# A context similarity moved from its own stage into the attention pipeline ahead of it

## The chip, the cores and the metric

The kernel runs as one program on the 8 cores of one Trainium2 chip. Each core has TensorE (PE), VectorE (DVE), ScalarE (ACT), GpSimd (POOL) and SyncE (SP, which issues the DMAs). Every engine runs its own list of instructions in order, and semaphores are all that ties the lists together. The metric is the device time of the slowest core in microseconds, as a median over runs.

## What is computed

A decoder of two layers over x of shape 2 x 2048 x 512. Layer 0 is a normalised attention, a cross attention over 77 context rows and a quantised feed-forward. Layer 1 is an attention with a memory that is carried from segment to segment (16 heads, segments of 64), then the context layer, then a mixture of 8 experts. The change concerns the second attention and the context layer:

```python
x = x + _L1_attn_ref(_layernorm(x), ...)           # segments in sequence, M and z carried
h = _layernorm(x)                                  # encoder_hc below; ctx has 77 rows
Sim = (h @ w1)[:, :, None] + (ctx @ w2)[:, None, :] + einsum('bid,bjd->bij', h * w3, ctx) + b_sim
A = softmax(Sim, axis=2); hq_hat = einsum('bij,bjd->bid', A, ctx)
Batt = softmax(max(Sim, axis=2), axis=1)           # over all 2048 rows of a batch
hc_bar = einsum('bi,bid->bd', Batt, h)             # one weighted mean per batch
x = x + concat([h, hq_hat, h * hq_hat, h * hc_bar]) @ W_qv + b_qv
x = x + experts(...)
```

Every row of a batch is needed for the row maximum and for the weighted mean; the rest of the context layer is needed only for the rows that a core owns.

## The kernel before

Four cores share a batch element. Each core computes layer 0 and the second attention for all 16 tiles of 128 rows of its batch element (so that no core has to wait for another), and from the context layer on it goes on with 4 tiles of its own and 2 of the 8 experts. Matrix products in float precision are made of three bf16 products (high x high, low x high, high x low); "high" is ACT's cast to bf16, "low" is DVE's or POOL's subtraction of it.

`l1_attention` is a software pipeline. `run_stages` gives each engine a list of (lag, stage): in turn i a stage works on tile i - lag, and the order of the list is the engine's order within the turn. PE's order in a turn (L1700) is turn_sk, read_memory(0), turn_a, queries, turn_probs, sum_update(0), turn_xn, keys, attend, read_memory(1), values, out_projection, sum_update(1), local_scores. DVE's (L1457) is shift (row maximum and subtraction of the scores), read_memory(0), low_a, remember(0), sigma_q, low_xn, statistics, combine, read_memory(1), sigma_k, residual, remember(1), and in four turns low_inner. The memory makes the turns depend on each other: read_memory needs the remember before it, sum_update needs DVE's from_memory (L1403), and remember needs sum_update. POOL does the scale of the layernorm and then `choose` (L1314, L1316), which adds a tile of x, times 0 or 1, into the core's own tiles. `once`, `each` and `finish` bind a stage to the first tile, the first four and the last.

The stage ends with a barrier of all engines. `l1_context_and_ffn` then runs a second pipeline over N = 20 tiles, the 4 own ones first and then all 16 of the batch: statistics, normalise, turn_xn (L2242), high_xn, low_xn, similarity (L2260, L2263) and tops (L1976, the negated row maximum); in their midst, every 5 turns, the own tiles' probabilities, context means (L2320), product and projection (L2333 and L2337), and at the head of it common_row (L2269, the constant row of the similarity), context_w1 (L2276) and inner_bias (L2285). When all maxima are there come the weights of the mean: the peak over all rows, the exponentials, weighted_sums (L2295), mean (L2304), and from these the weights w0 + w3 * mean (`mean_weights`, L2016, L2007) that project (L2345) needs. Then follow the inner projection and the experts.

## Time and profile before

| what | us |
|---|---|
| median of 3 runs | 1132.49 |
| time of the profiled execution | 1132.79 |
| its span, slowest core | 1131.0 |
| spans of the 8 cores | 1124.1 to 1131.0 |
| second attention, first statistics to last choice | 576.8 to 899.5 |
| context stage, first statistics to first project | 900.5 to 991.8 |

PE is busy 986.8 us (87% of the span), DVE 767.3, ACT 648.2 and POOL 363.0, at a mean granted PE clock of 0.948 of full speed on this core. A busy share is a mean over stages of different limits; what a change in one stage is worth has to be read from that stage. In the rows further down, a line number is one of the listing above, a time is counted from the start of the span, and a bracket at the end of a row is idle time of the engine before it and who ended it.

### The profile page before, as it was taken

Reading aid. Unit: us, or ns where it says so; the run is one execution under the profiler, and the core shown is the slowest. Engines: PE = TensorE matmul, PEld = TensorE weight load, DVE = VectorE, ACT = ScalarE, POOL = GpSimd, SP = SyncE. Lnnn points to the kernel's source line nnn. Section 1 sums busy time; section 2 is a strip of 40 time slices with the busy share of each in tenths; the row PEclk is TensorE's granted clock in tenths of the full one; section 3 lists DMA queues with packets and bytes.
Section 4 is the critical chain, followed back from the end, with each engine's and each line's share of the span. In section 5 each row is a group of like instructions: output and inputs, shape, how many; then the busy total and the mean of one; then the engine's idle time right before and its main releaser. Section 6 shows DMA issues by size and latency. Waiting matters only on the chain. (4 is left out here: it accounts for less than half of the span.)

```text
span 1131.0 us, 24967 instructions; the slowest of 8 cores (1124.1 to 1131.0 us)
## 1 busy us (share of the span) xinstructions
PE 986.8 (87%) x9652; PEld 663.5 (59%) x9722; DVE 767.3 (68%) x1553; ACT 648.2 (57%) x1422; POOL 363.0 (32%) x637
## 2 busy tenths in 40 slices
PE   3999976899989848988869999999999688799996
PEld 1454434566656514444447778777777455467885
DVE  4435425589999646889737888898888645476653
ACT  3234227777666638988947666666564144227763
POOL 2433422113334126788721031212122235332000
PEclk9999997899999989989989999999999869889999
DMA  8400800000000050000020000100000051003551
GB/s 261 154 2 30 268 0 2 1 2 1 1 2 2 2 196 1 1 1 1 1 81 2 2 2 3 39 3 2 3 2 2 23 190 38 1 2 130 187 164 43
DMA packets 13454, 52.24 MB, mean 46 GB/s; under 512 B 2635, under 2 KB 2891, under 8 KB 10008
## 3 DMA queue, kind: packets, MB, share of 16 engines
q1 hardware_dynamic: 12904, 47.49, 12.6%
q10 hardware_dynamic: 432, 3.15, 0.9%
q8 instruction: 78, 1.28, 0.5%
q14 instruction: 40, 0.33, 0.1%
HBM read 49.58 MB, written 1.05 MB: 45 GB/s over the span
## 5 line engine op out<-in xcount | busy, mean ns | idle before, releaser
L643 ACT ACTIVATE x_probs<-x_banks,x_ntop 128x77 f32<-128x77 f32 x256 | 79.1, 334 | 22.2 <-DVE x_ntop L525 22.2
L1300 POOL TENSOR_TENSOR a_rs<-a_mv,all_eps 128x1 f32<-128x1 f32 x16 | 3.0, 190 | 197.7 <-DVE a_mv L1349 197.7
L1115 PE MATMUL f_banks<-store_store,f_qhT 128*128 128x512 bf16 x248 | 59.0, 388 | 2.7 <-DVE all_x L1026 1.5
L1105 PE MATMUL f_banks<-store_first,f_qxT 128*128 128x512 bf16 x125 | 40.8, 409 | 22.6 <-ACT f_qxT L1041 22.5
L2084 DVE TENSOR_TENSOR store_store<-store_store 128x1024 bf16<-128x1024 f32 x30 | 37.2, 1241 | 28.0 <-ACT store_store L2134 27.9
L643 ACT ACTIVATION_READ_ACCUMULATOR x_probs<-x_banks,x_ntop 128x1 f32 x256 | 55.1, 215 | 0.0
L990 DVE SCALAR_TENSOR_TENSOR f_hid<-f_banks,store_scale,f_b 128x512 f32<-128x512 f32 x64 | 45.4, 745 | 13.3 <-DMA f_b<-in_b_f 8.3
L1637 PE MATMUL a_banks<-a_xh,store_wh 128*128 128x128 bf16 x512 | 50.5, 222 | 3.2 <-ACT a_v L1529 1.8
L2389 PE MATMUL l_banks<-all_x,store_store 128*128 128x256 bf16 x384 | 48.4, 277 | 4.2 <-DVE all_x L2112 3.2
L1637 PE MATMUL a_banks<-a_xl,store_wh 128*128 128x128 bf16 x512 | 50.4, 222 | 0.0
L1637 PE MATMUL a_banks<-a_xh,store_wl 128*128 128x128 bf16 x512 | 50.3, 222 | 0.0
L346 PE MATMUL a_banks<-a_wh,a_xl 128*128 128x512 bf16 x191 | 50.0, 385 | 0.0
L346 PE MATMUL a_banks<-a_wh,a_xh 128*128 128x512 bf16 x186 | 49.4, 385 | 0.4
L346 PE MATMUL a_banks<-a_wl,a_xh 128*128 128x512 bf16 x187 | 49.1, 382 | 0.3
L997 DVE TENSOR_REDUCE f_ah<-f_hid 128x1 f32<-128x2048 f32 x16 | 36.6, 2285 | 16.1 <-ACT f_hid L1053 15.8
L663 ACT COPY x_pT<-x_banks 77x512 f32<-77x512 f32 x64 | 35.1, 584 | 20.4 <-PE x_banks L744 20.4
L471 POOL TENSOR_TENSOR x_var_eps<-x_mv,all_eps 128x1 f32<-128x1 f32 x16 | 3.0, 189 | 134.8 <-DVE x_mv L503 134.8
L1115 PEld LDWEIGHTS f_banks<-store_store,f_qhT 128*128 128x128 bf16 x256 | 25.3, 99 | 33.6 <-issue 3.1
L733 PE MATMUL x_banks<-l_keys,x_qT 128*128 128x308 f32 x128 | 44.9, 439 | 0.0
L235 DVE TENSOR_SCALAR l_q_hat<-a_banks,a_rnorm 128x512 f32<-128x512 f32 x16 | 12.0, 751 | 48.1 <-POOL a_rnorm L206 48.1
L1053 ACT ACTIVATE f_hid<-f_hid 128x2048 f32<-128x2048 f32 x16 | 30.6, 1910 | 22.9 <-DVE f_hid L990 22.9
L2389 PEld LDWEIGHTS l_banks<-all_x,store_store 128*128 128x128 bf16 x384 | 37.7, 99 | 10.2 <-DVE all_x L2112 4.0
(380 smaller groups left out, 2979.2 us busy)
## 6 DMA issues: line engine op xcount, KB each, us to landing
store_store<-in_w_f SPq DMA_DIRECT2D x32, 512.0 KB, 4.2
store_store<-in_w_f SPq DMA_DIRECT2D x8, 1024.0 KB, 17.0
all_x<-in_x SPq DMA_DIRECT2D x16, 256.0 KB, 3.4
store_store<-in_w_x SPq DMA_DIRECT2D x4, 1024.0 KB, 7.9
store_store<-in_w_a ACTq DMA_DIRECT2D x3, 1024.0 KB, 12.3
store_store<-in_w_x0q SPq DMA_DIRECT2D x1, 1024.0 KB, 7.9
store_store<-in_w_x0k SPq DMA_DIRECT2D x1, 1024.0 KB, 10.4
store_store<-in_w_x0v SPq DMA_DIRECT2D x1, 1024.0 KB, 13.0
```

The costliest lines, as they stand in the source:

```text
L346: mm = nc.tensor.matmul(bank, s[:, p, c, :], half[:, j, c, :], start=n + c == 0, stop=n == 2 and c == DC - 1)
L643: e = nc.scalar.activation(probs[:, p, h], psS(j)[:, n], ACT.Exp, bias=ntop[:, p, h:h + 1], accum_out=total[:, p, h:h + 1])
L663: nc.scalar.copy(pT[:, g % 2].rearrange("k n t -> k (n t)"), psP(g)).then_inc(pT_ready, 1)
L733: nc.tensor.matmul(psS(j), qT[:, p, j, :], x0.keys[:, j].rearrange("p (n k) -> p n k", n=HC), start=False, stop=True).then_inc(scores, 1)
L990: nc.vector.scalar_tensor_tensor(out=hid[:, p, cols], in0=psH(n), scalar=ffn.scale[:, t:t + 1], in1=b1[:, cols], op0=ALU.mult, op1=ALU.add ...
L997: nc.vector.tensor_reduce(ah[:, p, 0:1], hid[:, p], AX_X, ALU.max, apply_absolute_value=True).then_inc(toph_ready, 1)
L1053: nc.scalar.activation(hid[:, p], hid[:, p], ACT.Gelu).then_inc(gelu_done, 1)
L1105: mm = nc.tensor.matmul(psH(n), qxT[:, p, c, :], ffn.up(c)[:, n * D:(n + 1) * D], start=c == 0, stop=c == DC - 1)
L1115: mm = nc.tensor.matmul(psY, qhT[:, p, c, :], ffn.down(c), start=c == 0, stop=c == FC - 1)
L1637: mm = nc.tensor.matmul(bank[:, j * P:(j + 1) * P], w[:, weight, c, j * P:(j + 1) * P], s[:, p, c, :], start=n + c == 0, stop=n == 2 and c ...
L2084: nc.vector.tensor_tensor(wl[:, r].rearrange("p w c t -> p (w c t)"), raw[:, r], wh[:, r].rearrange("p w c t -> p (w c t)"), ALU.subtract) ...
L2389: mm = nc.tensor.matmul(psE(j), w[:, r, 1, j], s[:, g % 2], start=f == 0 and n == 0, stop=f == FC - 1 and n == 2, skip_group_check=True)
```

## The change

The normalisation, the transposes, the similarity and the row maximum of all 16 tiles of the batch move from the context stage into turns of the second attention's pipeline, with lag 6 and 7. Their new stages are new_statistics, low_new and sim_tops on DVE, new_scale on POOL, new_normalise and high_new on ACT, turn_new and similarity on PE. common_row and inner_bias move with them, to the pipeline's turns 2 and 4 on PE. `choose` and choose_last come earlier in their engines' orders, since a tile may be overwritten by its normalised form only after it has been chosen. What is left in the context stage is the weighted mean and the 4 own tiles, in an order written out by hand on every engine: the mean's weights first, the own tiles in its gaps. The two high and low weights of the first experts' units move behind that. Cut to its core:

```diff
+        self.ntop = ph.sb("ntop", [P, TB])
...
+        psNew = ps[:, 5]
+        psSim, psRow, psBias = ps[:, 5, 0:K], ps[:, 5, P:P + K], ps[:, 5, 2 * P:2 * P + DC]
...
+            def new_scale(t, p):
+
+                reached(pool, new_mv_ready, t)
+                freed(pool, new_ready, t)
+                steps = [(new_rs[:, p, 0:1], new_mv[:, p, 1:2], eps[:], ALU.add),
+                         (new_rs[:, p, 1:2], new_rs[:, p, 0:1], minus_half[:, 0:1], ALU.pow),
+                         (new_rs[:, p, 2:3], new_mv[:, p, 0:1], new_rs[:, p, 1:2], ALU.mult),
+                         (new_rs[:, p, 3:4], new_rs[:, p, 2:3], minus_one[:], ALU.mult)]
+                for n, (to, a, b, op) in enumerate(steps):
+                    if n:
+                        reached(pool, new_rs_ready, t, n, 4)
+                    nc.gpsimd.tensor_tensor(to, a, b, op).then_inc(new_rs_ready, 1)
...
-            run_stages(pool, [(0, layernorm_scale), (4, once(low_context)), (6, each(low_w2)),
-                              (6, choose)])
+            run_stages(pool, [(6, choose), (6, new_scale), (0, layernorm_scale), (4, once(low_context)),
+                              (6, each(low_w2))])
...
+            def common_row():
+
+                dve.wait_ge(late.crow_psum, 1)
+                nc.vector.tensor_scalar(late.crow[:], psRow, late.bsim[:], None, ALU.add).then_inc(late.crow_ready, 1)
...
+            def new_statistics(t, p):
+
+                reached(dve, x_added, t)
+                nc.vector.bn_stats(new_stats[:, p, :], x[:, t]).then_inc(new_stats_done, 1)
+                reached(dve, new_stats_done, t)
+                freed(dve, new_rs_ready, t, 3, 4)
+                carry_wait(nc, dve, consts)
+                nc.vector.bn_aggr(new_mv[:, p, :], new_stats[:, p, :]).then_inc(new_mv_ready, 1)
+
+            def low_new(t, p):
+
+                reached(dve, new_high, t)
+                freed(dve, sim_psum, t)
+                flat = "p c t -> p (c t)"
+                nc.vector.tensor_tensor(new_l[:, p].rearrange(flat), psNew, new_h[:, p].rearrange(flat),
+                                        ALU.subtract).then_inc(new_low, 1)
+
+            def sim_tops(t, p):
+
+                reached(dve, sim_psum, t)
+                nc.vector.tensor_reduce(late.ntop[:, t:t + 1], psSim, AX_X, ALU.max, negate=True).then_inc(sim_top, 1)
...
-            run_stages(dve, [(4, shift), (3, read_memory(0)), (5, low_a), (3, remember(0)), (2, sigma_q),
+            run_stages(dve, [(4, shift), (3, read_memory(0)), (5, low_a), (6, finish(choose_last)), (6, new_statistics),
+                             (3, remember(0)), (7, sim_tops), (2, sigma_q),
                              (1, low_xn), (0, statistics), (4, combine), (3, read_memory(1)), (2, sigma_k),
-                             (5, residual), (3, remember(1)), (1, once(context_weights)),
-                             (10, each(low_inner)), (6, finish(choose_last))])
+                             (6, low_new), (5, residual), (3, remember(1)), (1, once(context_weights)),
+                             (3, once(common_row)), (5, once(inner_bias)), (10, each(low_inner))])
...
+            def new_normalise(t, p):
+
+                reached(act, new_rs_ready, t, 4, 4)
+                reached(act, chosen, t)
+                nc.scalar.activation(x[:, t], x[:, t], ACT.Identity, scale=new_rs[:, p, 1:2],
+                                     bias=new_rs[:, p, 3:4]).then_inc(new_ready, 1)
+
+            def high_new(t, p):
+
+                reached(act, newT_psum, t)
+                freed(act, sim_psum, t)
+                nc.scalar.copy(new_h[:, p].rearrange(flat), psNew).then_inc(new_high, 1)
...
-                             (2, keep_k), (2, keep_v), (0, normalise), (3, once(high_context)), (5, each(high_w2)),
+                             (6, new_normalise), (2, keep_k), (6, high_new), (2, keep_v), (0, normalise), (3, once(high_context)), (5, each(high_w2)),
...
+            def turn_new(t, p):
+
+                reached(pe, new_ready, t)
+                if t == 0:
+                    pe.wait_ge(late.bias_ready, 1)
+                freed(pe, sim_top, t, back=1)
+                for c in range(DC):
+                    mm = nc.tensor.transpose(psNew[:, c * P:(c + 1) * P], x[:, t, c * P:(c + 1) * P], ident[:])
+                mm.then_inc(newT_psum, 1)
+
+            def similarity(t, p):
+
+                reached(pe, new_low, t)
+                if t == 0:
+                    pe.wait_ge(late.gl_ready, 1)
+                nc.tensor.matmul(psSim, ones[0:1], late.crow[0:1], start=True, stop=False)
+                for n, (s, w) in enumerate([(new_h, late.gh), (new_l, late.gh), (new_h, late.gl)]):
+                    for c in range(DC):
+                        mm = nc.tensor.matmul(psSim, s[:, p, c], w[:, c], start=False, stop=n == 2 and c == DC - 1)
+                mm.then_inc(sim_psum, 1)
+
+            def common_row():
+
+                pe.wait_ge(late.wide_ready, DC)
+                for c in range(DC):
+                    mm = nc.tensor.matmul(psRow, late.wide[:, c], late.ctxT[:, c], start=c == 0, stop=c == DC - 1)
+                mm.then_inc(late.crow_psum, 1)
+
+            def inner_bias():
+
+                pe.wait_ge(late.crow_ready, 1)
+                pe.wait_ge(late.inner_in, 16)
+                for j in range(DC):
+                    for c in range(DC):
+                        mm = nc.tensor.matmul(psBias[:, j:j + 1], late.raw_inner[:, c, j * P:(j + 1) * P],
+                                              late.norm[:, 1, c:c + 1], start=c == 0, stop=c == DC - 1)
+                    mm.then_inc(late.bias_psum, 1)
...
-            run_stages(pe, [(3, turn_sk), (3, read_memory(0)), (5, turn_a), (2, queries), (4, turn_probs), (3, sum_update(0)),
-                            (1, turn_xn), (2, keys), (4, attend), (3, read_memory(1)), (2, values),
-                            (5, out_projection), (3, sum_update(1)), (3, local_scores)])
+            run_stages(pe, [(2, once(common_row)), (4, once(inner_bias)),
+                            (3, turn_sk), (3, read_memory(0)), (5, turn_a), (2, queries), (4, turn_probs), (3, sum_update(0)),
+                            (1, turn_xn), (2, keys), (7, similarity), (4, attend), (3, read_memory(1)), (2, values),
+                            (6, turn_new), (5, out_projection), (3, sum_update(1)), (3, local_scores)])
...
-            run_stages(pool, [(0, layernorm_scale), (0, spread(11, FIRST, low_first)),
-                              (5, finish(peak)), (6, finish(sum_weights)), (4, spaced(whole_xn)),
-                              (7, finish(add_biases))], N)
+            peak()
+            layernorm_scale(0, 0)
+            layernorm_scale(1, 1)
+            sum_weights()
+            layernorm_scale(2, 0)
+            layernorm_scale(3, 1)
+            run_stages(pool, [(0, whole_xn), (0, add_bias)], OWN)
+            for g in range(FIRST):
+                low_first(g)
...
-                nc.vector.tensor_reduce(col[:, 0:1], ntop[:, OWN:N], AX_X, ALU.min, negate=True).then_inc(peak_ready, 1)
+                nc.vector.tensor_reduce(col[:, 0:1], late.ntop[:], AX_X, ALU.min, negate=True).then_inc(peak_ready, 1)
...
-            run_stages(dve, [(5, tops), (0, statistics), (0, aggregate), (3, low_xn), (5, finish(peak)),
-                             (6, finish(minus_peak)), (7, finish(inverse_sum)), (6, spaced(divide)),
-                             (7, spaced(product)), (8, spaced(low_z)), (1, begin(common_row)), (11, begin(inner_bias)),
-                             (9, finish(mean_weights))], N)
+            peak()
+            statistics(0, 0)
+            aggregate(0, 0)
+            minus_peak()
+            statistics(1, 1)
+            aggregate(1, 1)
+            inverse_sum()
+            for k in (2, 3):
+                statistics(k, k % 2)
+                aggregate(k, k % 2)
+            low_xn(0, 0)
+            low_xn(1, 1)
+            tops(0, 0)
+            divide(0, 0)
+            low_xn(2, 0)
+            tops(1, 1)
+            divide(1, 1)
+            keep_means()
+            low_xn(3, 1)
+            tops(2, 0)
+            divide(2, 0)
+            product(0, 0)
+            low_z(0, 0)
+            tops(3, 1)
+            divide(3, 1)
+            product(1, 1)
+            low_z(1, 1)
+            scaled_weights(0)
+            scaled_weights(1)
+            product(2, 0)
+            low_scaled_weights(0)
+            low_z(2, 0)
+            product(3, 1)
+            low_scaled_weights(1)
+            low_z(3, 1)
+            scaled_weights(2)
+            scaled_weights(3)
+            low_scaled_weights(2)
+            low_scaled_weights(3)
...
-            run_stages(act, [(3, high_xn), (1, normalise), (0, spread(11, FIRST, high_weights)), (5, for_own(exponentials)),
-                             (6, finish(mean_exponentials)), (6, begin(keep_context)), (6, spaced(keep_pT)), (7, finish(keep_sums)),
-                             (7, spaced(high_z)), (9, finish(mean_weights))], N)
+            normalise(0, 0)
+            mean_exponentials()
+            normalise(1, 1)
+            high_xn(0, 0)
+            normalise(2, 0)
+            high_xn(1, 1)
+            keep_context()
+            normalise(3, 1)
+            keep_sums()
+            exponentials(0, 0)
+            high_xn(2, 0)
+            exponentials(1, 1)
+            high_xn(3, 1)
+            keep_pT(0, 0)
+            exponentials(2, 0)
+            keep_pT(1, 1)
+            high_z(0, 0)
+            exponentials(3, 1)
+            keep_pT(2, 0)
+            high_z(1, 1)
+            keep_pT(3, 1)
+            high_scaled_weights(0)
+            high_scaled_weights(1)
+            high_z(2, 0)
+            high_z(3, 1)
+            high_scaled_weights(2)
+            high_scaled_weights(3)
+            for g in range(FIRST):
+                high_weights(g)
...
-                pe.wait_ge(z_ready, OWN)
...
-            run_stages(pe, [(2, turn_xn), (4, similarity), (7, finish(weighted_sums)), (8, finish(mean)),
-                            (0, begin(common_row)), (2, spread(0, DC, context_w1)), (6, spread(0, DC, inner_bias)),
-                            (6, spaced(turn_probs)), (7, spaced(context_means)), (8, spaced(project_context))], N)
+            for c in range(DC):
+                context_w1(c)
+            turn_xn(0, 0)
+            turn_xn(1, 1)
+            weighted_sums()
+            similarity(0, 0)
+            turn_xn(2, 0)
+            similarity(1, 1)
+            turn_xn(3, 1)
+            turn_probs(0, 0)
+            mean()
+            similarity(2, 0)
+            turn_probs(1, 1)
+            context_means(0, 0)
+            similarity(3, 1)
+            turn_probs(2, 0)
+            project_context(0, 0)
+            context_means(1, 1)
+            turn_probs(3, 1)
+            project_context(1, 1)
+            context_means(2, 0)
+            project_context(2, 0)
+            context_means(3, 1)
+            project_context(3, 1)
```

## Rows read from the trace of the kernel before

**Rows 1.** Busy time by stretch: window, length, PE, PEld, DVE, ACT, POOL, clock, DMA.

```profile
813.65:832.15 18.50, 18.45 (x286) 14.39 (x288) 16.26 (x36) 11.30 (x21) 5.18 (x7) 1.00 0.01 2
...
900.54:991.80 91.26, 72.00 (x537) 47.98 (x543) 47.07 (x126) 35.22 (x64) 38.39 (x93) 0.80 0.22 78
```

**Rows 2.** DVE's timeline in a turn: start, us, engine, line, operation, tiles, count.

```profile
725.64 0.76 DVE L1372 SCALAR_TENSOR_TENSOR a_skq<-store_store 128x256 f32<-128x256 f32 x2
...
728.69 0.26 DVE L1431 RECIPROCAL a_inv<-a_banks 128x16 f32<-128x16 f32 x1 [0.69 <-PE a_banks L1695]
...
731.80 1.12 DVE L1398 TENSOR_TENSOR store_vd<-a_v,a_v_prev 64x512 f32<-64x512 f32 x1
...
734.96 0.69 DVE L1455 TENSOR_TENSOR all_x<-a_banks,all_x 128x512 f32<-128x512 f32 x1 [0.50 <-PE a_banks L1629]
...
736.85 0.75 DVE L1339 SCALAR_TENSOR_TENSOR store_inner_l<-store_store,store_norm,store_inner_h 128x512 bf16<-128x512 f32 x1
...
737.63 1.23 DVE L1422 TENSOR_REDUCE a_top<-a_banks 128x16 f32<-128x1024 f32 x1
...
741.25 0.68 DVE L1398 TENSOR_TENSOR store_vd<-a_v,a_v_prev 64x512 f32<-64x512 f32 x1
```

**Rows 3.** PE's timeline in the same turn and the next.

```profile
723.82 0.46 PE L1617 MATMUL a_banks<-store_vd,store_store 64*32 64x33 f32 x32
...
727.49 1.16 PE L1695 MATMUL a_banks<-store_store 128*64 128x66 f32 x32
...
742.88 0.46 PE L1617 MATMUL a_banks<-store_vd,store_store 64*32 64x33 f32 x32 [0.50 <-DVE a_from_memory L1403]
```

**Rows 4.** Chain that ended last, context stage: start, us, engine, tile, line, count.

```profile
905.05 1.71 PE l_banks L2276 x2
...
937.55 0.86 PE l_banks L2285 x8
...
964.19 2.54 PE l_banks L2337 x11
...
967.16 0.37 PE l_banks L2260 x2
...
972.56 0.98 PE l_banks L2320 x8
...
980.73 3.61 PE l_banks L2295 x32
...
991.80 7.66 PE l_banks L2345 x23
```

**Rows 5.** Timeline of the context stage.

```profile
900.54 0.69 DVE L1957 BATCH_NORM_STATS2 l_stats<-all_own 128x6 f32<-128x512 f32 x1 [1.05 <-PEq L87]
...
900.54 1.48 PE L2269 MATMUL l_banks<-store_ctxT,store_wide 128*128 128x77 f32 x8 [2.57 <-PEq L87]
...
903.94 1.11 PE L2242 MATMUL l_banks<-all_ident,l_own_n 128*128 128x128 f32 x4 [1.91 <-ACT l_own_n L2139]
...
905.71 0.69 DVE L1970 TENSOR_TENSOR store_wl<-l_banks,store_wh 128x512 bf16<-128x512 f32 x1 [1.28 <-ACT store_wh L2146]
...
968.12 0.24 DVE L1976 TENSOR_REDUCE l_ntop<-l_banks 128x1 f32<-128x77 f32 x1 [2.62 <-PE l_banks L2263]
...
975.86 0.10 PEld L2337 LDWEIGHTS l_banks<-store_first,l_zh 128*128 128x128 bf16 x1 [0.24 <-DVE l_zl L2041]
```

**Rows 6.** Timeline of the second attention's start.

```profile
582.70 0.61 PE L1637 MATMUL a_banks<-a_xh,store_wh 128*128 128x128 bf16 x4 [1.40 <-DVE a_xl L1356]
...
584.69 0.28 DVE L1331 TENSOR_SCALAR store_wide<-all_ones,store_wsim 128x128 f32<-128x128 f32 x1
```

**Rows 7.** Timeline of the second attention's end.

```profile
894.20 1.56 POOL L1314 TENSOR_SCALAR a_picked<-all_x,store_mine 128x512 f32<-128x512 f32 x1 [9.38 <-DVE all_x L1455]
...
895.85 1.26 POOL L1316 TENSOR_TENSOR all_own<-all_own,a_picked 128x512 f32<-128x512 f32 x1
...
898.74 0.75 DVE L1449 SCALAR_TENSOR_TENSOR all_own<-all_x,store_mine,all_own 128x512 f32<-128x512 f32 x1
```

More of the change, by code:

```diff
@@ L1806, in l1_context_and_ffn @@
             "last_ready x_added").split())
-        def source(t):
-            return own[:, t] if t < OWN else x[:, t - OWN]
-        def normal(t):
-            return own_n[:, t] if t < OWN else x[:, t - OWN]
-        def high(t, p):
-            return xh[:, t] if t < OWN else th[:, p]
-        def low(t, p):
-            return xl[:, t] if t < OWN else tl[:, p]
-        def for_own(stage):
-            return lambda t, p: stage(t, p) if t < OWN else None
-        def spaced(stage):
-            return lambda t, p: stage(t // APART, t // APART % 2) if t % APART == 0 and t // APART < OWN else None
-        def begin(stage):
-            return lambda t, p: stage() if t == 0 else None
-        def finish(stage):
-            return lambda t, p: stage() if t == N - 1 else None
-        def spread(first, count, stage):
-            return lambda t, p: stage(t - first) if first <= t < first + count else None
         def own_freed(eng, sem, k, n=1, per=1, back=2):
@@ L1918, in whole_xn, with add_bias @@
                 tt(xf[:, p], xh[:, k].rearrange(flat), xl[:, k].rearrange(flat), ALU.add).then_inc(xf_ready, 1)
-            def add_biases():
-                pool.wait_ge(bias_in, 16)
-                reached(pool, xn_ready, OWN - 1)
-                for k in range(OWN):
-                    tt(own[:, k], own[:, k], bias[:], ALU.add).then_inc(b_added, 1)
+            def add_bias(k, p):
+                if k == 0:
+                    pool.wait_ge(bias_in, 16)
+                reached(pool, xn_ready, k)
+                tt(own[:, k], own[:, k], bias[:], ALU.add).then_inc(b_added, 1)
             def inner_roots(k, p):
@@ L2138, in normalise @@
                 reached(act, rs_ready, t, 4, 4)
-                nc.scalar.activation(normal(t), source(t), ACT.Identity, scale=rs[:, p, 1:2],
+                nc.scalar.activation(own_n[:, t], own[:, t], ACT.Identity, scale=rs[:, p, 1:2],
                                      bias=rs[:, p, 3:4]).then_inc(xn_ready, 1)
@@ L2156, in mean_exponentials @@
                 act.wait_ge(npeak_ready, 1)
-                nc.scalar.activation(weights[:], ntop[:, OWN:N].unsqueeze(2).to_broadcast([P, TB, DK]), ACT.Exp,
+                nc.scalar.activation(weights[:], late.ntop[:].unsqueeze(2).to_broadcast([P, TB, DK]), ACT.Exp,
                                      scale=-1.0, bias=col[:, 2:3], accum_out=col[:, 3:4]).then_inc(w_ready, 1)
@@ L2247, in turn_xn @@
                 reached(pe, xn_ready, t)
-                freed(pe, xl_ready, t, n=N)
-                turn(psT(p), normal(t)).then_inc(xnT_psum, 1)
+                own_freed(pe, xl_ready, t)
+                turn(psT(p), own_n[:, t]).then_inc(xnT_psum, 1)
             def similarity(t, p):
                 reached(pe, xl_ready, t)
-                freed(pe, top_ready, t, back=1, n=N)
-                if 1 <= t <= OWN:
-                    reached(pe, exp_ready, t - 1)
-                if t == 0:
-                    pe.wait_ge(late.crow_ready, 1)
+                own_freed(pe, top_ready, t, back=1)
+                own_freed(pe, exp_ready, t, back=1)
                 nc.tensor.matmul(psS, ones[0:1], late.crow[0:1], start=True, stop=False)
-                for n, (s, w) in enumerate([(high(t, p), late.gh), (low(t, p), late.gh), (high(t, p), late.gl)]):
+                for n, (s, w) in enumerate([(xh[:, t], late.gh), (xl[:, t], late.gh), (xh[:, t], late.gl)]):
                     for c in range(DC):
@@ L2264, in similarity @@
                 mm.then_inc(sim_psum, 1)
-            def common_row():
-                for c in range(DC):
-                    mm = nc.tensor.matmul(psR, late.wide[:, c], late.ctxT[:, c], start=c == 0, stop=c == DC - 1)
-                mm.then_inc(late.crow_psum, 1)
             def context_w1(c):
@@ L2278, in context_w1 @@
                     mm.then_inc(late.cw_psum, 1)
-            def inner_bias(j):
-                if j == 0:
-                    pe.wait_ge(late.crow_ready, 1)
-                for c in range(DC):
-                    mm = nc.tensor.matmul(psB[:, j:j + 1], late.raw_inner[:, c, j * P:(j + 1) * P], late.norm[:, 1, c:c + 1],
-                                          start=c == 0, stop=c == DC - 1)
-                mm.then_inc(late.bias_psum, 1)
             def weighted_sums():
                 pe.wait_ge(w_ready, 1)
-                pe.wait_ge(z_ready, OWN)
                 for t in range(TB):
@@ L2327, in project_context @@
                     pe.wait_ge(late.cw_kept, 1)
-                if k == 1:
-                    pe.wait_ge(late.bias_ready, 1)
                 if k == OWN - 1:
```

79 lines of the change are left out of this document (39 added, 40 removed).

## The prediction

> **What bounds the kernel now.** I read the page's shares first (PE 87% busy, 95% of full clock: no single wait to remove), then the busy time by stretch, to find which engine sets each stage. In one turn of the second attention's pipeline [rows 1] PE is busy 18.45 of 18.50 us at full clock, DVE 16.26: the stage is PE's, but DVE has only some 2 us to spare. The context stage, 900.54 to 991.80, is the opposite: PE busy 72 of 91.26 us, granted clock 0.80. So the change moves work out of a loose stage into a tight one, and the question is what a turn of the tight one costs.
>
> Next the order of time inside a turn. DVE waits twice per turn for PE: 0.69 us for the attention values and 0.50 us for the output projection [rows 2]. At 736.85 four turns carry one extra DVE instruction (low_inner, 0.75 us); there PE stands 0.50 us at sum_update for DVE's from_memory [rows 3]. So the two engines are already a ring, and what DVE gains in length shows up at once.
>
> **What moves, and the PE side of it.** Per batch tile PE takes four transposes (turn_new) and thirteen matmuls (similarity). The similarity runs 968.12 - 967.16 = 0.96 us from its first matmul to the reduction behind it [rows 4, 5]; four transposes of this kind last 1.11 us at half clock (1.2 of 2.4 GHz) [rows 5], so some 0.5 at full. PE alone would turn in 18.45 + 1.45 = 19.9 us.
>
> **The DVE side, which I think is longer.** sim_tops of a tile stands in DVE's order behind remember(0) and ahead of sigma_q, and it waits for the similarity that PE runs in the same turn behind keys. Until now DVE did sigma_q, low_xn and the statistics while PE did keys; all that is now queued behind the wait, and combine, read_memory(1), sigma_k, the residual and remember(1) behind it. The new ring: from DVE's shift to PE's sum_update 742.88 - 737.63 = 5.25; sum_update, turn_xn and keys up to the place where attend stood, 727.49 - 723.82 = 3.67 [rows 2, 3]; similarity 0.96 and its maximum 0.24 [rows 5]; sigma_q to the end of remember(1) 736.85 - 725.64 = 11.21, less the two waits, which DVE now comes too late for, 10.02; the new low_new 0.69 (as the row at 905.71 [rows 5]). Sum 20.83. The new statistics (about 1.1 us) cost nothing here: DVE would wait 3.67 + 0.96 = 4.6 us between from_memory and the maximum and has low_a, the statistics and remember(0), about 3 us, to do in it; without that cover they would add their 1.1.
>
> From the sum comes off one collision. DVE's subtraction at L1398 takes 1.12 us when POOL adds beside it and 0.68 alone [rows 2]. POOL's choose is now first in its order and runs from x_added on, beside remember(1) and the shift, which read PSUM. I take the 0.44 off: 20.4 us a turn, +1.9. The Trainium skill (SBUF — State Buffer, SBUF: two separate sides) has it that a DVE operation with two SBUF inputs and a POOL operation that reads SBUF lock each other out for a whole instruction, and the trace agrees with 1.12 against 0.68; by that rule the collision goes with the new order; were it to stay, the turn would be 20.8 and the kernel 4 us later. Bounds of a turn: +1.4 (PE's alone) and +2.3.
>
> **Sum for the attention stage.** Nine turns have all stages and the similarity: 9 x 1.9 = 17.0. The turn before has transposes only: 0.4. In the two after, DVE's front stages have run out and PE sets the turn: 2 x 1.4 = 2.8. In the next two similarity and transposes stand in line before attend and the output projection, partly at half clock: 2 x 1.8 = 3.6.
>
> Head: common_row is first on PE in the turn of the first queries, and waits for DVE's context_weights. Its last row is done at 584.69 + 0.28, the eight passes take 1.48 us, so queries start at 586.5 instead of 582.70 [rows 5, 6]: +3.8, and 3.5 taken because PE's clock rises a little earlier in that work. inner_bias, 32 passes, holds PE 4 x 0.86 = 3.4 [rows 4] two turns later, with crow's addition before it: 3.6; DVE's shift is no cover, since its read_memory(0) needs PE's readout.
>
> The last tiles are the sharpest place. turn_new of tile 14 stands on PE ahead of the output projection of tile 15 and waits for new_normalise, which waits for new_scale on POOL, which is now queued behind choose(14): 894.20 to 895.85 + 1.26 = 897.11 [rows 7]. From bn_stats to the transposes is 903.94 - 900.54 = 3.40 us [rows 5], of which about 1.1 (bn_stats and its aggregate) runs beside choose; so transposes at 899.4, projection at 900.0, twelve matmuls (2.54 for eleven [rows 4]) to 902.8, residual done at 903.7 instead of 898.74: +5.0 (+7.8 if PE has dropped to half clock). Then nothing covers tile 15: choose_last 0.75, bn_stats to low part 905.71 - 900.54 = 5.17, 0.69, similarity 1.6 (0.96 to 1.9 by the clock), maximum 0.24: 8.45 where 0.75 stood: +7.7.
>
> Together 17.0 + 0.4 + 2.8 + 3.6 + 3.5 + 3.6 + 5.0 + 7.7 = 43.6 us later into the context stage (37 to 50).
>
> **What the context stage gives back.** PE in its new order: context_w1 4 x 1.71 at half clock, 6.3 taken as it rises before the end; two tiles turned 1.0; weighted_sums 3.6 (its weights need two POOL reductions and one ACT instruction, covered by context_w1, or some 2 us bare): 10.9. Three similarities 2.9, two more tiles turned 1.0, mean 0.9 (priced as eight such passes of inner_bias), two turned probabilities 0.6, one wait of about 0.7 for the first maximum and exponential: 17.1. Then four times: context_means 0.98, the wait for z and its low part 975.86 - 973.54 = 2.3, which also hides the context part of the projection and the fourth similarity, and twelve matmuls 2.8: 6.1 each, 24.4 [rows 4, 5]. That is 41.5 at full clock; the blocks have a hole of about a microsecond in six, as those of before, which fell to half clock at times, so 3 more: 44.5 (41.5 to 57). scaled_weights run in DVE's holes; without that cover they would add the 5 us they take now. Against 91.26 [rows 1]: -46.8. The first 23 matmuls of project take 7.66 us [rows 4], at full clock 5.3; PE comes to them without a hole now: -2.3. POOL's low_first, moved behind the biases, may hold inner_roots 0.5. Sum -48.6. The DMAs do not change: SP issues the same list, and w_1's reader starts no earlier than its landing.
>
> Net 43.6 - 48.6 = -5.0. The profiled execution has a span of 1131.0 and a time of 1132.79, 0.3 above the median of 1132.49; so about 1127.5.
>
> **Rivals.** (a) PE sets the turn: sim_tops finds its maximum ready and each of the nine turns costs 1.4. For it: PE's 18.45 of 18.50. Against: the ring above, and the 0.50 us that PE already waits. 1127.5 - 9 x 0.5 = 1123. (b) The other side: PE runs the four own blocks at half clock. For it: clock 0.80 in this stage with the same holes [rows 1]. A block is then 2 x (0.98 + 2.8) + 2.3 = 9.9; four cost 15.1 more, less the 3 I allow, plus the 2.3 of project lost: 1142, slower than before. It decides from some 5 us on, that is from one and a half blocks more at half clock than allowed. Against: no wait on tiles of the batch is left in the stage. (c) The moved work hides in the loop (DVE idle 2.2 of 18.50 us): the nine turns and two after cost nothing, 1127.5 - 19.8 = 1108. Against: PE has 0.05 us free. (d) The ring picks up a further wait of some 3.2 us a turn, say of PE for ACT, which has keep_k, high_new and keep_v in line: 1127.5 + 9 x 3.2 = 1156. Against: ACT's two additions are 1.4 us, and what it feeds is wanted a turn later.
>
> **How the numbers follow.** Mine 0.53, (a) 0.17, (b) 0.16, (c) 0.08, (d) 0.06. The likeliest's own range is 1120 to 1136. To leave out no more than 2 in 10 the range takes in (a) and (b) and stops short of (c) and (d): 1115 to 1143. About 2%, or 22.6 us, is what a measurement tells from no change: faster 0.08 (case c), within 0.86 (mine, a, b), slower 0.06 (d).
>
> **What would show it.** A turn between two shifts of 20.4 us, with DVE idle ahead of the maximum reduction of about 2 us and no wait left ahead of the reciprocal of combine: the ring is right; 19.9 and no such idle time: (a). The context stage starting 40 us or more later than 900.54; if less than 30, the loop was priced too high. The first project matmul about 44 us after that start; the granted clock there says whether (b). The output projection of tile 15 behind choose(14) and new_scale on POOL. I'm wrong altogether if similarity on PE waits for low_new of the turn before, which I count as early.

## The result, and the profile after

The changed kernel takes 1162.3 us (median, 1161.6 to 1165.6) against 1132.6 us of the kernel before on the same chip: a ratio of 1.0267, 95% interval 1.0245 to 1.0288. It is slower by 30 us, where 5 us less had been forecast, and it lies outside the range. The profiled execution has a span of 1160.0 us on core 6, the core of the rows before too (1131.0).

Three places tell it on that core. The context stage starts at 947.86 in place of 900.54: +47.3 (forecast +43.6). From there to the first matmul of project it takes 75.3 us in place of 91.3: -16.0 (forecast -46.8). From project to the end it takes 136.9 in place of 139.2: -2.3 (forecast -2.3). The sum is +29.0, the difference of the spans. Against the forecast 30.8 us are missing in the context stage and 3.7 ahead of it. Of the 30.8, 26.5 lie ahead of the third own tile's transposes on PE (986.25, 38.4 us into the stage; by the forecast's terms 10.9 and one similarity, some 11.9), and 4.3 behind them (36.9 us for 32.6).

The answer to [rows 1] is the busy time by stretch of after: one turn of the loop, the context stage up to project, and that stage's first two stretches (the columns are those of [rows 1]).

```profile
754.03:775.06 21.03, 20.31 (x306) 15.73 (x306) 17.86 (x42) 13.32 (x24) 5.58 (x11) 1.00 0.01 2
...
947.86:970.45 22.59, 5.12 (x8) 1.51 (x9) 2.01 (x8) 0.86 (x2) 2.34 (x9) 0.65 0.82 264
970.45:986.25 15.80, 7.69 (x55) 3.29 (x55) 2.39 (x8) 2.69 (x6) 2.64 (x10) 0.72 0.00 1
...
947.86:1023.12 75.26, 43.72 (x211) 23.76 (x213) 21.78 (x48) 15.71 (x34) 17.02 (x28) 0.71 0.25 80
```

In the stage's first 22.6 us no engine is busy for more than 5.12. PE's work was indeed cut (43.7 us busy where 72.0 stood), but the stage is 31.5 us longer than that work. PE's timeline, which answers to [rows 4, 5], has the two holes:

```profile
947.86 5.12 PE L2394 MATMUL l_banks<-store_store,store_ctxT 128*77 128x512 f32 x8 [1.41 <-PEq L87]
970.45 1.12 PE L2369 MATMUL l_banks<-all_ident,l_own_n 128*128 128x128 f32 x4 [17.47 <-ACT l_own_n L2242]
...
972.90 4.53 PE L2403 MATMUL l_banks<-all_x,l_weights 128*32 128x512 f32 x32
...
986.25 1.11 PE L2369 MATMUL l_banks<-all_ident,l_own_n 128*128 128x128 f32 x4 [5.57 <-ACT l_own_n L2242]
```

Both end with ScalarE's normalisation of an own tile (17.47 and 5.57 us idle), and that one waits for POOL's scale. The chain of the work that ended last, over the context stage of after, says what POOL waited for (start, us, what):

```profile
948.08 9.38 issue
957.46 0.39 POOL l_col L1980
...
958.92 9.24 issue
...
971.82 4.92 issue
...
979.07 4.89 issue
```

"issue" is time in which the engine waited for nothing that the profile shows. Four pieces make 28.4 us together. PE has context_w1 (5.12 us) to do under the first of them, so 23 us come through, and they are PE's two holes (17.47 and 5.57). POOL's own idle times below are longer by 0.2 to 1.9 us, as the first part of each lies under other work. POOL's timeline of after shows what stands at either end of them:

```profile
947.82 0.10 POOL L2014 MEMSET l_minus_one<- 128x1 f32 x1 [6.38 <-POOLq L87]
957.46 0.38 POOL L1980 PARTITION_ALL_REDUCE l_col<-l_col  x1 [9.54 <-issue]
968.16 0.18 POOL L1964 TENSOR_TENSOR l_rs<-l_mv,all_eps 128x1 f32<-128x1 f32 x1 [10.32 <-issue]
...
976.73 0.40 POOL L1985 PARTITION_ALL_REDUCE l_col<-l_col  x1 [5.87 <-issue]
983.96 0.18 POOL L1964 TENSOR_TENSOR l_rs<-l_mv,all_eps 128x1 f32<-128x1 f32 x1 [6.82 <-issue]
```

Each time POOL changes from its other instructions (a memset the first time, tensor_tensor else) to the reduction over partitions, or back, 6 to 10 us pass in which it does nothing that the profile shows. The change put the order peak, two scales, sum, two scales at the head of POOL's list: four such changes, one behind the other, on the path of everything else. In the kernel before the two reductions stood together, and the timeline of its POOL has two changes:

```profile
966.31 1.15 POOL L1918 TENSOR_TENSOR l_xf<-store_wh,store_wl 128x512 f32<-128x512 bf16 x1
976.13 0.38 POOL L1907 PARTITION_ALL_REDUCE l_col<-l_col  x1 [8.66 <-DVE l_col L1991]
977.64 0.39 POOL L1912 PARTITION_ALL_REDUCE l_col<-l_col  x1 [1.13 <-ACT l_weights L2157]
984.96 1.25 POOL L1925 TENSOR_TENSOR all_own<-all_own,l_bias 128x512 f32<-128x512 f32 x1 [6.93 <-issue]
```

The one into the reduction lies under 8.66 us of waiting for VectorE's column, whose reduction starts at 975.82; the reduction follows it at 976.13, so by then POOL was ready for it. The one out of it (6.93 us, "issue") delays the biases alone, which nobody needs so soon. That last row stood in the trace before the forecast, which does not use it.

### The profile page after: what moved, and what is told of

Same layout as the page of the kernel before. It is cut to its first block and busy times, and to the rows that moved or that the text cites. A ratio compares the mean times of both kernels' runs of the same rounds, so it can differ in the third digit from the quotient of the medians.

```text
span 1160.0 us, 24963 instructions; the slowest of 8 cores (1148.3 to 1160.0 us)
## 1 busy us (share of the span) xinstructions
PE 992.2 (86%) x9655; PEld 669.3 (58%) x9722; DVE 757.8 (65%) x1553; ACT 648.9 (56%) x1422; POOL 366.5 (32%) x637
## 5 line engine op out<-in xcount | busy, mean ns | idle before, releaser
L1105 PE MATMUL f_banks<-store_first,f_qxT 128*128 128x512 bf16 x125 | 41.1, 411 | 24.5 <-ACT f_qxT L1041 24.3
L997 DVE TENSOR_REDUCE f_ah<-f_hid 128x1 f32<-128x2048 f32 x16 | 36.6, 2285 | 16.1 <-ACT f_hid L1053 15.9
L663 ACT COPY x_pT<-x_banks 77x512 f32<-77x512 f32 x64 | 35.1, 585 | 20.5 <-PE x_banks L744 20.5
L744 PE MATMUL x_banks<-all_ident,x_probs 128*77 128x128 f32 x256 | 38.8, 285 | 4.6 <-DVE x_probs L536 4.6
```

What stands on the lines that cost most here:

```text
L663: nc.scalar.copy(pT[:, g % 2].rearrange("k n t -> k (n t)"), psP(g)).then_inc(pT_ready, 1)
L744: mm = nc.tensor.transpose(psP(g)[:, n * P:(n + 1) * P], probs[:, p, g * HC + n, :], ident[:])
L997: nc.vector.tensor_reduce(ah[:, p, 0:1], hid[:, p], AX_X, ALU.max, apply_absolute_value=True).then_inc(toph_ready, 1)
L1105: mm = nc.tensor.matmul(psH(n), qxT[:, p, c, :], ffn.up(c)[:, n * D:(n + 1) * D], start=c == 0, stop=c == DC - 1)
```

## The experiments

**Theory A**: POOL pays 6 to 10 us at every change of its kind of instruction. **Theory B**: the transfers of weights, which fill the DMA engines (0.97 to 0.99) from 950 to 965, hold up whatever POOL does. Each ratio is to the kernel before on the same chip (1133.1 to 1133.8 us); that of after alone is 1.0267.

**e1_scales_first** keeps the reductions on POOL but puts them together behind the scales; VectorE's and ScalarE's orders follow (left out here):

```diff
-            peak()
             layernorm_scale(0, 0)
             layernorm_scale(1, 1)
-            sum_weights()
             layernorm_scale(2, 0)
             layernorm_scale(3, 1)
+            peak()
+            sum_weights()
...
```

> The changed kernel with another order in the context stage: POOL computes the scales of all four own tiles first and only then the two reductions over partitions, back to back; VectorE and ScalarE follow that order. No instruction is added or removed. Theory A (POOL pays 6 to 10 us whenever it changes between tensor_tensor and the reduction over partitions; after has four such changes in a row at 947.92, 957.84, 970.86 and 977.13 of its trace): two changes are left, one in and one out. The weights are ready some 10 us earlier, the third and fourth own tile no longer wait for a change, project begins some 58 us after the stage start in place of 75.3 (55 to 62), time 1145 us (1141 to 1150). Theory B (the weights' transfers, 97 to 99 per cent of the DMA engines from 950 to 965, hold up whatever POOL does): the scales are as late as now, project 70 to 76 us after the start, time 1157 to 1163 us.

1146.4 us, ratio 1.0108 (1.0092 to 1.0124): 16 us of the 30 come back by an order alone. Project begins 54.8 to 61.2 us after the stage's start on the eight cores.

**e2_matrix_reduce** takes the reductions from POOL:

```diff
-                nc.gpsimd.partition_all_reduce(col[:, 1:2], col[:, 0:1], P, bass.bass_isa.ReduceOp.max)...
+                nc.tensor.transpose(ps[0:1, 5, 0:P], col[:, 0:1], ident[:])...
+                nc.vector.tensor_reduce(col[0:1, 1:2], ps[0:1, 5, 0:P], AX_X, ALU.max, negate=True)...
+                nc.tensor.matmul(ps[:, 5, P:P + 1], ones[0:1], col[0:1, 1:2], start=True, stop=True)...
...
-                nc.gpsimd.partition_all_reduce(col[:, 4:5], col[:, 3:4], P, bass.bass_isa.ReduceOp.add)...
+                nc.tensor.matmul(ps[:, 5, 2 * P:2 * P + 1], ones[:], col[:, 3:4], start=True, stop=True)...
...
```

> The changed kernel with the two reductions over partitions taken from POOL and done by TensorE (the column of maxima turned into a row, its maximum on VectorE, that one number spread by a matmul with ones; the sum by a matmul with ones). The transfers are the same. Theory A (changes of POOL's kind of instruction): no change is left, and project begins 44.5 to 49 us after the stage start as forecast (75.3 now), time 1133 us (1130 to 1138). Theory B (the transfers): POOL's small instructions on the scales stay late, project 65 to 76 us after the start, time 1152 to 1163 us.

1130.2 us, ratio 0.9973 (0.9961 to 0.9985): all 30 us come back, and 3 more than the kernel before. PE's timeline of its slowest core (core 3) is the one that the forecast had drawn:

```profile
949.54 1.91 PE L2387 MATMUL l_banks<-store_store,store_ctxT 128*77 128x512 f32 x2
951.38 0.58 PE L2514 MATMUL l_banks<-l_col,all_ones 1*128 1x1 f32 x2
...
957.24 0.28 PE L2519 MATMUL l_banks<-l_col,all_ones 128*128 128x1 f32 x2
957.45 3.64 PE L2396 MATMUL l_banks<-all_x,l_weights 128*32 128x512 f32 x32
...
992.61 0.38 PE L2445 MATMUL l_banks<-store_wh 128*128 128x512 bf16 x1
```

From the first pass of context_w1 to project 43.1 us (42.8 to 46.2 over the cores; forecast 44.5). L2514 spreads the maximum. The weighted sums start at 957.45, with context_w1 and two turned tiles as the whole cover, as the prediction had it for reductions that cost nothing. The transfers run as before (a DMA share of 0.88 up to 965), so theory B falls.

**e3_weights_later** and **e7_quiet_change** hold the transfers back. e3 changes after by one line ahead of the weights on SP; e7 does the same to e1_scales_first:

```diff
+            sp.wait_ge(sum_known, 1)      (e3)
+            sp.wait_ge(peak_known, 1)     (e7)
             for r in range(RING):
                 sp.dma_start(raw[:, r], d["w_f1"][r]).then_inc(raw_in[r], 16)
```

> The changed kernel; SP holds the five megabytes of weights back until the second reduction over partitions is done, so that no transfer of size runs beside the first three changes on POOL. Theory A: each of the changes stays, at the 5.9 and 6.8 us that the later two take in after (9.5 and 10.3 the first two), so at most 7 us are gained and part goes to later weights: time 1156 us (1153 to 1163). Theory B: with the DMA engines idle POOL's first 20 us shrink to a few: time 1138 us (1133 to 1145).

> e1_scales_first with the five megabytes of weights held back until the first reduction over partitions is done. It takes the two parts of a change apart. If running transfers lengthen a change: the first one takes 5.7 to 6.5 us on every core in place of the 7.9 to 15.9 of e1_scales_first, and with it the time falls by some 5 us, to 1141 us (1138 to 1144). If the length has another cause (the place in the program, what POOL did before): the first change stays at 8 to 16 us and the time at 1145 to 1149 us.

e3: 1161.7 us, ratio 1.0235 (1.0210 to 1.0260). e7: 1146.0 us, ratio 1.0104 (1.0084 to 1.0125), no other time than e1's. The length of each change, worked out from POOL's timelines of all eight cores as the time between the two instructions (us, least to most; * where the transfers of weights run by that core's own issues):

```
                   into       back       into       back
after              5.7- 9.5*  9.3-14.1*  5.8- 9.0   6.7- 7.6
e3_weights_later   5.7- 6.9   6.9- 7.5   5.7-10.3   8.3-12.9*
e1_scales_first    7.9-15.9*  6.9- 8.0
e7_quiet_change    5.5- 6.3   9.8-15.1*
kernel before      (hidden)   6.7- 7.5
```

A change in a quiet stretch takes 5.5 to 6.9 us into the reduction and 6.6 to 8.0 back; beside the transfers it takes up to 15.9. e7 is the clean pair: the change that had been lengthened falls to 5.5 to 6.3 on every core, and the next one, beside which the transfers now run, rises nearly as much (4.7 us on the mean of the cores for 5.9 gained). So the transfers stretch a change but don't make it, and moving them moves the loss: e7's expectation of 5 us was a miss, since it left out that the second change would be under them. Project begins 52.4 to 58.2 us after the stage's start in e7, some 3 us earlier than in e1 on the mean; the times show none of it. Two single cores stand out while their own transfers rested: core 3 in the third change of e3 (10.3 us, the others 5.7 to 6.1) and core 5 in that of after (9.0, the others 5.8 to 6.9). Core 3 is the last to come to the stage in e3 and core 5 the first in after, so other cores moved their weights just then; that this is the cause was only argued.

**e6_one_between** tests the price in the kernel before, by one instruction of 128x1 on POOL:

```diff
                 nc.gpsimd.partition_all_reduce(col[:, 1:2], col[:, 0:1], P, bass.bass_isa.ReduceOp.max).then_inc(peak_known, 1)
+                tt(between[:], minus_one[:], eps[:], ALU.add)
...
```

> The kernel before, with one instruction more: a tensor_tensor of 128x1 on POOL into a spare tile, between its two reductions over partitions. No transfer of size runs there (the DMA engines are at 0.00 to 0.02 from 965 to 985). Theory A (POOL pays some 7 us to leave the reduction and 6 to come back): two further changes, the second reduction starts 12 to 13 us later than its 1.13 us after the first, the mean and the own tiles wait for it, time 1143 us (1139 to 1147). Theory B (POOL is late only beside transfers): one more 0.19 us instruction, time 1132 to 1135 us.

1138.2 us, ratio 1.0043 (1.0026 to 1.0059): +5 us for one instruction of 0.18 us. POOL's timeline on the slowest core (core 7), and the line of PE's that waits for it:

```profile
976.19 0.38 POOL L1908 PARTITION_ALL_REDUCE l_col<-l_col  x1 [9.27 <-DVE l_col L1993]
983.65 0.18 POOL L1909 TENSOR_TENSOR l_between<-l_minus_one,all_eps 128x1 f32<-128x1 f32 x1 [7.08 <-issue]
989.68 0.40 POOL L1914 PARTITION_ALL_REDUCE l_col<-l_col  x1 [5.85 <-issue]
996.77 5.88 POOL L1927 TENSOR_TENSOR all_own<-all_own,l_bias 128x512 f32<-128x512 f32 x4 [6.70 <-issue]
```

```profile
981.68 3.64 PE L2297 MATMUL l_banks<-all_x,l_weights 128*32 128x512 f32 x32
990.42 1.84 PE L2306 MATMUL l_banks<-l_col,all_x 128*128 128x1 f32 x8 [5.10 <-DVE l_col L2003]
```

The price is theory A's (7.08 and 5.85, no transfer near), but the expected 10 us was too much: PE still had the last own block and the weighted sums to do, and only 5.10 us came through.

**e4_tops_later** goes to the other half of the sum, the loop:

```diff
-            ... (3, remember(0)), (7, sim_tops), (2, sigma_q), (1, low_xn), (0, statistics), (4, combine), ...
+            ... (3, remember(0)), (2, sigma_q), (1, low_xn), (0, statistics), (7, sim_tops), (4, combine), ...
```

> The changed kernel with one stage moved in VectorE's order of the second attention: the row maximum of a tile stands behind sigma_q, low_xn and the statistics of the next tiles instead of ahead of them. It says how much of the longer loop turn (20.25 us against 18.5 before, without the step of the inner weights) is the ring named in the prediction. If the ring: the 2.3 us that VectorE waits ahead of the maximum is filled, the turn goes to 18.9 to 19.3 us, 9 to 15 turns gain 1.0 to 1.4 each, time 1150 us (1145 to 1154). If TensorE's own work sets the turn: 20.0 us or more, time 1158 to 1163 us. The hole in the context stage stays at 75 us to project in both.

1159.1 us, ratio 1.0226 (1.0211 to 1.0242), the case of TensorE's own work: 3 to 5 us better than after, and the turn goes from 20.2 to 19.9 us (21.0 to 20.5 where the inner step stands in it). VectorE's timeline in a turn, where the maximum no longer waits but the reciprocal does again:

```profile
742.96 0.24 DVE L1391 TENSOR_REDUCE store_ntop<-a_banks 128x1 f32<-128x77 f32 x1
744.05 0.26 DVE L1488 RECIPROCAL a_inv<-a_banks 128x16 f32<-128x16 f32 x1 [0.85 <-PE a_banks L1804]
```

So the ring is real but worth 0.4 to 0.5 us a turn: behind it stands TensorE, at 19.9, the figure of rival (a).

**e9_tops_and_matrix** joins e2 and e4:

> e2_matrix_reduce and e4_tops_later together: the two reductions on TensorE, the row maximum behind the next tiles' statistics. If the two gains add (32 us of the one, 4 of the other, at two places of the program): 1127 us (1125 to 1129). If the turn was not what e4_tops_later gained by: 1129 to 1132 us.

1128.0 us, ratio 0.9947 (0.9934 to 0.9961): the two gains add, less a little.

**e5_drain**, **e8_drain_again** and **e10_last_turn** try the wait of projection 15 for choose(14), on top of e2 or e9. All put turn_new behind the output projection; they differ in the stages behind it:

```diff
 PE:  -(6, turn_new), (5, out_projection)          +(5, out_projection), (6, turn_new)                               (e5, e8)
 DVE: -(6, low_new), (5, residual)                 +(7, low_new), (3, remember(0)) in the next turn                  (e5)
 DVE: -(6, low_new), (5, residual)                 +(5, residual), (3, remember(1)), (6, low_new)                    (e8)
 ACT: -(6, high_new), (2, keep_v), (0, normalise)  +(2, keep_v), (0, normalise), (6, high_new)                       (e8)
 PE:  -(6, turn_new), (5, out_projection)          +(6, unless(turn_new)), (5, out_projection), (6, only(turn_new))  (e10)
 DVE: -(6, low_new), (5, residual)                 +(6, unless(low_new)), (5, residual), (6, only(low_new))          (e10)
```

(only: tile 14 alone; unless: all but tile 14.)

> e2_matrix_reduce with the order of the second attention changed as well: the row maximum behind the next tiles' statistics (as in e4_tops_later), TensorE's turn of the normalised tile behind the output projection, and VectorE's split of it a turn later. It tests the step of the prediction by which the projection of tile 15 waits for choose(14) through the turn of tile 14. If so: the projection of tile 15 starts some 5 to 6 us earlier and the loop keeps the 0.3 to 0.5 us a turn of e4_tops_later, time 1121 us (1118 to 1125). If the projection then waits for something else, or the split of the tile delays the loop's memory update: 1127 to 1133 us.

> e9_tops_and_matrix with TensorE's turn of the normalised tile behind the output projection, as in e5_drain, but with the two stages behind it placed to suit: ScalarE's copy of the turned tile behind its copy of v and the next tile's normalisation, VectorE's split of it behind the memory update of the same turn. In e5_drain ScalarE stood 5.38 us a turn at that copy with the copy of v behind it, and similarity(14) stood ahead of projection 15 waiting 2.91 for the split. If these two were what took the gain: the turn is again 20.5 us with the inner step, projection 15 starts 5 us earlier than in e9_tops_and_matrix, time 1122 us (1119 to 1125). If the drain is set by the chain of tile 15 whatever stands ahead of it: 1126 to 1130 us.

> e9_tops_and_matrix with the turn of the normalised tile behind the output projection for tile 14 alone (with VectorE's split of it behind the last residual); the loop's order is left as it is. In e8_drain_again the last residual came 16.3 us after the last shift (23.2 in e9_tops_and_matrix) but the loop's turns took 21.6 in place of 20.5. If the wait for choose(14) is a matter of that one place in the order: turns of 20.5, 16 to 17 us from the last shift to the last residual, time 1121 us (1118 to 1124). If the drain's gain is given back by the chain of the last tile: 1126 to 1129 us.

e5: 1134.7 us, ratio 1.0021 (1.0011 to 1.0031), worse than e2 and worse than either case expected. ScalarE's timeline in a turn and PE's at the last tiles show two new waits, of ScalarE at the copy of the turned tile with the copy of v behind it, and of similarity(14) ahead of projection 15:

```profile
754.84 0.59 ACT L1555 CAST store_store<-a_banks 128x512 bf16<-128x512 f32 x1 [5.38 <-PE a_banks L1672]
...
756.91 0.59 ACT L1600 COPY a_v<-a_banks 128x512 f32<-128x512 f32 x1
```

```profile
933.56 0.44 PE L1680 MATMUL a_banks<-store_crow,all_ones 1*128 1x77 f32 x2 [2.91 <-DVE store_store L1385]
```

e8: 1125.6 us, ratio 0.9936 (0.9922 to 0.9949), between the two cases expected. The last residual comes 16.3 us after the last shift (23.0 to 24.5 in e9), but the turns with the inner step take 21.6 in place of 20.5, and one of them 23.2 on most cores. e10 leaves the loop alone: turns of 20.5 again, 16.1 to 17.5 us from the last shift to the last residual, and 1116.2 us, ratio 0.9852 (0.9838 to 0.9867). It beats the kernel before by 17 us, and it is 5 us below the expected 1121. Not all of that is the earlier projection. The context stage of e10 lasts 39.5 us in place of e9's 42.8 to 46.1. The busy time of the stage up to project and of its middle, for e2 (core 3) and then e10 (core 3), shows the granted clock as the difference:

```profile
965.00:972.00 7.00, 7.00 (x44) 5.01 (x45) 3.99 (x11) 1.94 (x9) 2.82 (x2) 0.56 0.62 244
...
949.54:992.61 43.07, 38.40 (x217) 20.83 (x217) 21.59 (x48) 14.64 (x33) 14.76 (x24) 0.85 0.42 139
```

```profile
954.00:961.00 7.00, 6.24 (x45) 3.89 (x44) 2.84 (x7) 1.74 (x7) 2.82 (x2) 1.00 0.68 234
...
938.38:977.93 39.55, 34.11 (x218) 18.49 (x218) 21.50 (x48) 14.68 (x33) 14.75 (x24) 0.96 0.47 152
```

The stage is as short in e8 (39.5 to 39.7 us, a granted clock of 0.95 on its slowest core), but not in e5 (42.9 to 46.2), which also has turn_new behind the projection. So that order alone doesn't bring the clock; what does, no run isolates.

## Why the prediction was wrong, point by point

**The step that failed** is one clause of the context stage's sum: "its weights need two POOL reductions and one ACT instruction, covered by context_w1, or some 2 us bare". The sum took the first of the two, nothing (6.3, 1.0 and 3.6 are its 10.9), and left out the time that POOL passes idle before it comes to a reduction (whose own rows are 0.38 and 0.39 us) and before it goes on to something else. It also left out who stands behind them: in the new order POOL's scales of all four own tiles, and on VectorE the statistics of tiles 1 to 3, which stand behind minus_peak and inverse_sum. The price of that place is 28.4 us of "issue" in the chain, of which 23 came through as holes of PE. An estimate from the row of before: 4 x 6.93 less the 6.3 of context_w1 under the first of them would have added 21 us, and the forecast would have been 1149, still below the measured time. e2 bears out the rest of the stage's sum: with the reductions elsewhere it lasts 43.1 us (42.8 to 46.2 over the cores) for a forecast of 44.5. e1 shows the same from the other side, and e6 in the kernel before.

The Trainium skill (GPSIMD Engine Reference, 2.1 Instruction dispatch) has it that the first call to a freshly loaded kernel (there a program of POOL's own cores) pays about 6 us to load its code, with no instruction in the profile to show it. The size agrees: 5.5 to 6.3 us into the reduction on the eight cores of e7. But here it isn't a first call alone: the second reduction of after pays again (5.8 to 6.9 us, on one core 9.0), and so does the way back (6.6 to 8.0); beside transfers it took up to 15.9. That POOL loads code in that time isn't shown: in quiet changes such as the one back in the kernel before (978.04 to 984.96) and the second one in of e6 (983.83 to 989.68) the trace has no DMA packet at all on that core. The same page (4.1 Engine selection) names POOL for a reduction over partitions; here e2 is the better choice by 32 us against after and by 16 against e1, for columns of 128 numbers on the path.

**No rival had it.** (d), 1156 for a further wait in the loop, came nearest in time, by another mechanism and at another place. (b), half clock in the own blocks, came in part: the granted clock is 0.71 over the stage of after and 0.85 in e2, and from the third own tile's transposes to project after takes 36.9 us where e2 takes 30.8. The holes come ahead of that stretch; that they brought the clock down there is only argued.

**The loop was right.** Forecast: a turn of 20.4 us, VectorE idle about 2 us ahead of the maximum, no wait ahead of the reciprocal, the collision at vd gone. VectorE's timeline of after, the answer to [rows 2]:

```profile
754.03 1.22 DVE L1479 TENSOR_REDUCE a_top<-a_banks 128x16 f32<-128x1024 f32 x1
...
757.64 0.68 DVE L1455 TENSOR_TENSOR store_vd<-a_v,a_v_prev 64x512 f32<-64x512 f32 x1
...
764.10 0.24 DVE L1391 TENSOR_REDUCE store_ntop<-a_banks 128x1 f32<-128x77 f32 x1 [2.35 <-PE a_banks L1683]
...
766.52 0.22 DVE L1488 RECIPROCAL a_inv<-a_banks 128x16 f32<-128x16 f32 x1
...
774.27 0.75 DVE L1396 SCALAR_TENSOR_TENSOR store_inner_l<-store_store,store_norm,store_inner_h 128x512 bf16<-128x512 f32 x1
775.06 1.22 DVE L1479 TENSOR_REDUCE a_top<-a_banks 128x16 f32<-128x1024 f32 x1
```

Every sign is there: 2.35 us idle at 764.10, none at 766.52, 0.68 us at 757.64, and 21.03 from shift to shift with the 0.75 us of the inner step in it, or 20.2 without (18.5 before). The shift of the last tile is 29.3 us later (883.33, then 912.67). But e4 corrects the weight of it: without that ring the turn would still take 19.9.

**The last tiles were right in kind, and the half clock was the case that came.** PE's timeline of after, the answer to [rows 7]:

```profile
931.62 1.11 PE L1672 MATMUL a_banks<-all_ident,all_x 128*128 128x128 f32 x4 [4.62 <-ACT all_x L1548]
932.53 1.91 PE L1738 MATMUL a_banks<-store_wh,a_ah 128*128 128x512 bf16 x4
934.24 1.91 PE L1738 MATMUL a_banks<-store_wh,a_al 128*128 128x512 bf16 x4
```

PE idles 4.62 us for the normalised tile 14 and then runs four matmuls in 1.71 us (934.24 - 932.53) at a granted clock of 0.50 where those of e10 take 0.88 at 1.00: the sum had +5.0, or +7.8 at half clock, and took the first. The tail behind the last residual is 10.2 us in place of 2.5, the forecast +7.7. The two turns up to the last residual took 11.5 us more than before, where the sum had 3.6 + 5.0 = 8.6.

**One more term was too small, and luck hid it.** inner_bias was to hold PE 3.6 us; the first turn between two shifts grew by 6.8 (17.03, then 23.83). PE's timeline of after on core 6 and on core 3:

```profile
611.13 5.36 PE L1699 MATMUL a_banks<-store_norm,store_store 128*128 128x1 f32 x32 [0.23 <-DVE store_crow L1364]
```

```profile
606.65 3.73 PE L1699 MATMUL a_banks<-store_norm,store_store 128*128 128x1 f32 x32 [0.23 <-DVE store_crow L1364]
```

From 612 to 618 the granted clock is 0.58 on core 6 and 1.00 on core 3, whose first turn is 20.55; the two cores do the same work, and why one of them fell no run shows. The stage started only 3.7 us later than forecast because the second attention began 2.1 us earlier on this core in after (first statistics at 574.65, 576.78 before). From there on the sum is short by 5.8 us: 3.2 here, 2.9 at the last tiles, 0.7 at the head, less 0.9 in the loop.

**Project** gained the 2.3 us that were forecast (1.8 with the 0.5 us allowed for low_first, of which the time behind the stage shows nothing).

## What to carry to other kernels

Price an instruction of POOL by the idle time on the way to it and away from it, not by its own row alone: look in the trace for idle time marked "issue" on either side of it, and count how often the new order goes to and fro. Work that moves from the end of a stage to its head loses the cover it had, so ask for each of its instructions what hid it there. A reduction over partitions of a single column can go to TensorE, and one exception in an order (tile 14 alone) can be worth more than the same order for the whole loop.

## What was not expected of the hardware

An instruction of 0.18 us on POOL made the kernel before 5 us slower (e6), since it stood between two reductions. A change of POOL's kind of instruction took from 5.5 to 15.9 us by whether transfers of weights ran beside it. And with one wait less at the end of the loop the stage behind it was shorter too: in e10 it ran at a granted clock of 0.96 (0.85 on core 0 and 0.79 on core 7 of e9) and lasted 39.5 us in place of 42.8 to 46.1.
